# Keeping 28 of 49 blocks of x in SBUF from the first stage to the attention's end, and accumulating transposes there

## The edit

`start_sums` loads x of the first 28 blocks into a lasting tile (`kept`). `finish_messages` reads x there and writes x1 over it; x1 is still stored to the table in DRAM. `finish_attention` reads x1 there and puts the turned sum in the same place. The turned sums of blocks 28 to 33 stay in a second tile (`kept_late`), as they did. The two accumulating products with the identity become two accumulating transposes, in all 49 blocks. TensorE's loop over the 28 blocks is written out in both stages (`fixed=True`). In `attend`, three tiles of the branch that does not run share storage with others.

```diff
+        self.kept = sb("kept", [P, self.EARLY, BLOCK])            # EARLY = 28, in Graph
 # start_sums, load
-                    sp.dma_start(x_in[b][:, :], rows_of(g.x, n * BLOCK)).then_inc(x_loaded[b], 16)
+                    sp.dma_start(block_of(g, kept, n, x_in[b]), rows_of(g.x, n * BLOCK)).then_inc(x_loaded[b], 16)
+            over_early_blocks(g, eng, body, fixed=True)            # TensorE
+def over_early_blocks(g, eng, body, fixed=False):
+    for first, end, kept in kept_ranges(g, late=False):
+        for i in range(first, end) if fixed and kept else loop(eng, first, end):
+            body(i * 2, i, 0, False, kept)
+            body(i * 2 + 1, i, 1, False, kept)
+    body(g.BLOCKS - 1, g.BLOCKS // 2, 0, True, NOT_KEPT)
 def block_of(g, kept, n, buffer):
-    return g.kept[:, bass.ds(n, 1), :].rearrange("p a c -> p (a c)") if kept else buffer[:, :]
+    if kept == KEPT:
+        return g.kept[:, bass.ds(n, 1), :].rearrange("p a c -> p (a c)")
+    if kept == KEPT_LATE:
+        return g.kept_late[:, bass.ds(n - g.EARLY, 1), :].rearrange("p a c -> p (a c)")
+    return buffer[:, :]
 # finish_messages
                 sp.dma_start(sums_in[b][:, :], rows_of(g.sums[0], n * BLOCK)).then_inc(s["sums_loaded"][b], 16)
+                if kept:
+                    return
...
-                dve.scalar_tensor_tensor(out=total[b][:, :], in0=sums_in[b][:, :], scalar=0.0, in1=x_in[b][:, :],
+                dve.scalar_tensor_tensor(out=total[b][:, :], in0=sums_in[b][:, :], scalar=0.0,
+                                         in1=block_of(g, kept, n, x_in[b]),
...
+                x1_rows = block_of(g, kept, n, x1[b])
...
-                act.wait_ge(s["x1_stored"][b], i * 16)
+                if not kept:
+                    act.wait_ge(s["x1_stored"][b], i * 16)
...
-                    last_row = act.activation(x1[b][:, row], total[b][:, row], ACT.Identity,
+                    last_row = act.activation(x1_rows[:, row], total[b][:, row], ACT.Identity,
...
-                pool.dma_start(rows_of(g.x1_table, n * BLOCK), x1[b][:, :]).then_inc(s["x1_stored"][b], 16)
+                pool.dma_start(rows_of(g.x1_table, n * BLOCK), block_of(g, kept, n, x1[b])
+                               ).then_inc(s["x1_stored"][b], 16)
 # finish_attention
                 sp.dma_start(sums_in[b][:, :], rows_of(g.attn_sums, n * BLOCK)).then_inc(s["sums_loaded"][b], 16)
+                if kept:
+                    return
...
-                pe.wait_ge(s["x1_loaded"][b], i * 16 + 16)
+                if not kept:
+                    pe.wait_ge(s["x1_loaded"][b], (i - g.EARLY // 2) * 16 + 16)
...
-                        pe.matmul(to, x1_in[b][:, at:at + D], g.ident[:, :], start=True, stop=False)
-                        mm = pe.matmul(to, mean_v[b][:, at:at + D], g.ident[:, :], start=False, stop=True)
+                        pe.matmul(to, x1_rows[:, at:at + D], g.ident[:, :], start=True, stop=False,
+                                  is_transpose=True)
+                        mm = pe.matmul(to, mean_v[b][:, at:at + D], g.ident[:, :], start=False, stop=True,
+                                       is_transpose=True)
```

More of the change, by code:

```diff
@@ L57 @@
 CLIP = 5.0
+NOT_KEPT, KEPT, KEPT_LATE = range(3)
 def rows_of(table, first, n=BLOCK, rows=ROWS):
@@ L130, in __init__ @@
         self.TAIL_PARTS = (self.N - (self.BLOCKS - 1) * BLOCK) // ROWS
-        self.RESIDENT = min(34, self.BLOCKS - 3)
+        self.EARLY = 28
+        self.RESIDENT = 34
         self.TAIL_EDGES = self.E - 3 * self.QUARTER - (self.GROUPS - 2) * P
@@ L137, in __init__ @@
         self.SPARE_ROWS = self.NP
+        assert self.EARLY % 2 == 0 and self.RESIDENT % 2 == 0
+        assert self.EARLY < self.RESIDENT < self.BLOCKS - 1
         assert self.N % ROWS == 0 and self.BLOCKS % 2 == 1 and self.BLOCKS > 2
@@ L460, in _, with load @@
         def _(sp):
-            def load(i, b, last=False):
-                n = i * 2 + b
+            def load(n, i, b, last, kept):
                 sp.wait_ge(x_turned[b][1], i)
@@ L470, in load, with body @@
                 else:
-                    sp.dma_start(x_in[b][:, :], rows_of(g.x, n * BLOCK)).then_inc(x_loaded[b], 16)
[L473 to L476, removed]
+                    sp.dma_start(block_of(g, kept, n, x_in[b]), rows_of(g.x, n * BLOCK)).then_inc(x_loaded[b], 16)
+            over_early_blocks(g, sp, load)
         @block.tensor
         def _(pe):
-            def body(i, b, last=False):
-                n = i * 2 + b
+            def body(n, i, b, last, kept):
+                x_rows = block_of(g, kept, n, x_in[b])
                 pe.wait_ge(x_loaded[b], i * 16 + 16 * (len(pieces) if last else 1))
@@ L487, in body @@
                         at = (4 * h + r) * D
-                        mm = pe.transpose(ps_turn[h][:, r * P:(r + 1) * P], x_in[b][:, at:at + D], g.ident[:, :])
+                        mm = pe.transpose(ps_turn[h][:, r * P:(r + 1) * P], x_rows[:, at:at + D], g.ident[:, :])
                     mm.then_inc(x_turned[b][h], 1)
@@ L497, in body @@
                     mm.then_inc(projected[h], 1)
[L499 to L502, removed]
+            over_early_blocks(g, pe, body, fixed=True)
         @block.scalar
@@ L1186, in over_blocks, with kept_ranges @@
     body(g.BLOCKS - 1, g.BLOCKS // 2, 0, True)
-def over_kept_blocks(g, eng, body):
[L1191 to L1196, removed]
-def block_of(g, kept, n, buffer):
-    return g.kept[:, bass.ds(n, 1), :].rearrange("p a c -> p (a c)") if kept else buffer[:, :]
+def kept_ranges(g, late=True):
+    ends = [(g.EARLY // 2, KEPT), (g.BLOCKS // 2, NOT_KEPT)]
+    if late:
+        ends.insert(1, (g.RESIDENT // 2, KEPT_LATE))
+    first = 0
+    for end, kept in ends:
+        yield first, end, kept
+        first = end
+def over_early_blocks(g, eng, body, fixed=False):
[4 more added lines that the diff above has]
+    body(g.BLOCKS - 1, g.BLOCKS // 2, 0, True, NOT_KEPT)
+def over_kept_blocks(g, eng, body):
+    for first, end, kept in kept_ranges(g):
+        for i in loop(eng, first, end):
+            body(i * 2, i, 0, False, kept)
+            body(i * 2 + 1, i, 1, False, kept)
+    body(g.BLOCKS - 1, g.BLOCKS // 2, 0, True, NOT_KEPT)
+def block_of(g, kept, n, buffer):
+    if kept == KEPT:
[3 more added lines that the diff above has]
+    return buffer[:, :]
 def row_statistics(g, dve, s, total, stats, moments, n):
@@ L1236, in _, with load @@
         def _(sp):
-            def load(n, i, b, last):
+            def load(n, i, b, last, kept):
                 sp.wait_ge(s["residual_added"][b], i)
@@ L1244, in load, with body @@
                                  ).then_inc(s["x_loaded"][b], 16)
-            over_blocks(g, sp, load)
+            over_early_blocks(g, sp, load)
         @block.vector
         def _(dve):
-            def body(n, i, b, last):
+            def body(n, i, b, last, kept):
                 dve.wait_ge(s["sums_loaded"][b], i * 16 + 16)
-                dve.wait_ge(s["x_loaded"][b], i * 16 + 16 * (len(pieces) if last else 1))
+                if not kept:
+                    dve.wait_ge(s["x_loaded"][b], (i - g.EARLY // 2) * 16 + 16 * (len(pieces) if last else 1))
                 dve.wait_ge(s["normed"][b], i)
-                dve.scalar_tensor_tensor(out=total[b][:, :], in0=sums_in[b][:, :], scalar=0.0, in1=x_in[b][:, :],
+                dve.scalar_tensor_tensor(out=total[b][:, :], in0=sums_in[b][:, :], scalar=0.0,
+                                         in1=block_of(g, kept, n, x_in[b]),
                                          op0=ALU.max, op1=ALU.add).then_inc(s["residual_added"][b], 1)
@@ L1266, in body @@
                                          op1=ALU.mult).then_inc(s["shifts_ready"], 1)
-            over_blocks(g, dve, body)
+            over_early_blocks(g, dve, body)
         @block.scalar
         def _(act):
-            def body(n, i, b, last):
+            def body(n, i, b, last, kept):
+                x1_rows = block_of(g, kept, n, x1[b])
                 act.wait_ge(s["row_moments"], n + 1)
@@ L1278, in body, with store @@
                 act.wait_ge(s["shifts_ready"], n + 1)
-                act.wait_ge(s["x1_stored"][b], i * 16)
+                if not kept:
+                    act.wait_ge(s["x1_stored"][b], i * 16)
                 for r in range(ROWS):
                     row = slice(r * D, (r + 1) * D)
-                    last_row = act.activation(x1[b][:, row], total[b][:, row], ACT.Identity,
+                    last_row = act.activation(x1_rows[:, row], total[b][:, row], ACT.Identity,
                                               bias=minus_mean[:, r, :], scale=inverse[:, r, :])
                 last_row.then_inc(s["normed"][b], 1)
-            over_blocks(g, act, body)
+            over_early_blocks(g, act, body)
         @block.gpsimd
         def _(pool):
-            def store(n, i, b, last):
+            def store(n, i, b, last, kept):
                 pool.wait_ge(s["normed"][b], i + 1)
```

(45 more changed lines are left out.)

## The program it belongs to

```python
# h after three rounds of message passing
x1 = _layernorm(x + h)
# wV, Z: sums over edges of exp(score) * V and of exp(score)
h_attn = wV / (Z[:, :, None] + ATTN_EPS)
y = batch_norm(x1 + h_attn, gamma1, beta1)
z = batch_norm(y + relu(y @ W1 + b1) @ W2 + b2, gamma2, beta2)
out = _layernorm(x1 + z)
```

## The kernel as it stood

| what | value |
|---|---|
| median of 3 runs | 5385.8 us (5380.78 to 5386.93) |
| profiled execution: own time, span | 5395.43 us, 5393.9 us |
| PE, DVE, ACT, POOL busy, share of the span | 86%, 55%, 34%, 59% |
| `finish_messages`, 3420 to 3490 us | DVE 54.01 us, ACT 50.98 us, DMA share 0.89, 316 GB/s |
| `finish_attention`, 4580 to 4650 us (first 34 blocks) | PE 64.96 us (555 matmuls), DVE 55.64 us, clock 1.00, DMA share 0.80, 265 GB/s |
| its end, 4710 to 4740 us (blocks behind the 34th) | PE 7.67, 8.05, 7.78 us of each 10, clock 1.00, 1.00, 0.83, DMA share 0.98, 0.92, 0.93 |
| `finish_output`, 5150 to 5394 us | PE 89.07 us (368 transposes), clock 0.50 |

### Its profile

How to read it: one execution, slowest core, us unless ns; L and a number is a source line. 1 busy time by engine, 2 the same in 40 slices (tenths; PEclk the granted TensorE clock), 3 DMA queues, 4 the chain that set the end, 5 groups by cost and what they waited for, 6 DMA issues and landing times. The chain is left out here.

```text
span 5393.9 us, 119789 instructions
## 1 busy us (share of the span) xinstructions
PE 4628.8 (86%) x30208; PEld 3752.2 (70%) x30208; DVE 2941.7 (55%) x8276; ACT 1842.7 (34%) x3788; POOL 3159.4 (59%) x3430
## 2 busy tenths in 40 slices
PE   7799999977999999889999998009999997989933
PEld 7677777766777777677777776008888886854422
DVE  3355554533554555334554544766666675755577
ACT  2222222222222222232222222654444443223388
POOL 1488888832888888417888886117888885000001
PEclk9899999999999999999999999559999998999955
DMA  8799999977888888787888887879999997830357
GB/s 274 222 200 200 200 199 202 199 214 255 171 170 169 171 171 169 169 299 165 169 171 171 169 170 143 317 262 198 204 204 203 204 205 172 270 129 0 113 195 248
DMA packets 730867, 1043.10 MB, mean 193 GB/s; under 512 B 99257, under 2 KB 553366, under 8 KB 730806
## 3 DMA queue, kind: packets, MB, share of 16 engines
q0 software_dynamic: 315568, 455.80, 42.9%
q1 hardware_dynamic: 411862, 585.50, 37.0%
q10 hardware_dynamic: 3376, 1.12, 0.1%
HBM read 660.90 MB, written 381.12 MB: 193 GB/s over the span
## 5 line engine op out<-in xcount | busy, mean ns | idle before, releaser
L734 POOL DMA_DIRECT2D sums<-window_sums_m x1176 | 1082.5, 1412 | 156.5 <-issue 75.7
L666 POOL DMA_INDIRECT gathered_m<-sums,numbers_m x784 | 779.5, 994 | 260.9 <-issue 239.5
L1081 ACT COPY window_sums_m<-ps_sum_m 128x512 f32<-128x512 f32 x588 | 315.7, 589 | 1408.1 <-PE ps_sum_m L1022 1403.3
L1008 PE MATMUL ps_turn_m<-target_row_m,windows_m 128*128 128x128 f32 x4704 | 625.1, 276 | 0.0
L964 PE MATMUL ps_msg_m<-Wm2n_sb,hidden_m 128*128 128x128 f32 x4704 | 579.8, 276 | 2.7 <-issue 2.7
L1008 PEld LDWEIGHTS ps_turn_m<-target_row_m,windows_m 128*128 128x128 f32 x4704 | 576.3, 193 | 0.0
L1022 PE MATMUL ps_sum_m<-messages_m,spread_m 128*128 128x128 f32 x4704 | 573.6, 275 | 2.4 <-DVE messages_m L1136 2.4
L950 PE MATMUL ps_hidden_m<-turned_m,Wm_sb 128*128 128x512 f32 x1176 | 554.0, 593 | 0.0
L954 PE MATMUL ps_hidden_m<-turned_m,Wm_sb 128*128 128x512 f32 x1176 | 552.6, 592 | 0.0
L1022 PEld LDWEIGHTS ps_sum_m<-messages_m,spread_m 128*128 128x128 f32 x4704 | 548.9, 192 | 2.9 <-DVE messages_m L1136 2.9
L964 PEld LDWEIGHTS ps_msg_m<-Wm2n_sb,hidden_m 128*128 128x128 f32 x4704 | 547.2, 191 | 5.1 <-ACT hidden_m L1062 5.1
(11 more groups left out here) (167 smaller groups left out, 7474.5 us busy)
## 6 DMA issues: line engine op xcount, KB each, us to landing
offsets_m<-offset_table SPq DMA_DIRECT2D x294, 256.0 KB
sums<-window_sums_m POOLq DMA_DIRECT2D x588, 128.0 KB
sums<-window_sums_m POOLq DMA_DIRECT2D x294, 192.0 KB
sums_in_u<-sums SPq DMA_DIRECT2D x98, 512.0 KB
sums<-new_sums_u POOLq DMA_DIRECT2D x98, 512.0 KB, 4.6
windows_m<-sums SPq DMA_DIRECT2D x392, 128.0 KB
windows_m<-sums SPq DMA_DIRECT2D x196, 192.0 KB
attn_sums<-zeros SPq DMA_DIRECT2D x99, 272.0 KB, 3.3
```

What stands on the lines that cost most here:

```text
L666: pool.indirect_dma_start(out=into, out_offset=None, in_=table, in_offset=bass.IndirectOffsetOnAxis(ap=index, axis=0)).then_inc(s["gathere ...
L734: pool.dma_start(window_of(table, bases[j], j), rows_in, accum_op=ALU.add).then_inc(s["scattered"][b][j], 16)
L1008: mm = pe.matmul(to, windows[b][:, FIRST[j] + c, :], target_row[b][:, FIRST[j] + c, :], start=(c == 0), stop=(c == SPANS[j] - 1))
L1081: last = act.copy(window_sums[b][:, 4 * u:4 * u + 4, :].rearrange("p c f -> p (c f)"), ps_sum[u][:, :])
```

## Timing with the edit

The edit saved 0.87% of the run time.

The changed kernel takes 5338.61 us (median of 4 runs, 5335.18 to 5341.22) beside 5386.36 us for the kernel before on the same chip (median of 4, 5380.78 to 5387.27). The ratio is 0.9913, with a 95% interval of 0.9901 to 0.9926: 47.75 us less.

The account below looks back on a forecast made before the run. In finish_attention TensorE and the load of x1 were to give way to VectorE, in finish_messages VectorE's chain was to stay; 7 + 12 + 2 - 2 = 19 us won, for 5367 us, 8 times in 10 between 5352 and 5380.

Parts of the forecast that it names:

- the main mechanism: finish_attention, 28 blocks: without the load of x1 and with 16 transposes for 32 passes, TensorE needs 2.1 us and VectorE bounds.
- blocks 34 to 48: finish_attention, blocks behind 28 to 33: bound by the DMA engines (shares 0.92 to 0.98), so they stay as they are.
- the stage's new time per block: finish_attention, 28 blocks: from 4.03 us to VectorE's 3.2 us busy, about 3.5 with gaps; 0.43 us won each, 12 in all.
- The clock: finish_attention: TensorE, idle a third of the time, may get the low clock (0.50 in finish_output), 3.9 us for 16 transposes.
- Blocks 28 to 33: finish_attention, the blocks after the 28 kept ones: they gain 1 or 2 us.
- The forecast of 7 us: finish_messages, 28 blocks: 4.86 us a block against VectorE's staying chain of 4.55; some 0.25 us won each.
- What was feared on the other side: Both stages: written-out TensorE code arrives late, stalling 56 blocks by about 0.6 us each, 34 us, for 5400 us.
- a loop more: Some stages: one more loop exit, together with TensorE's longer code, costs 2 us.

## Review

### Why the prediction was wrong

**Main cause.** The kernel is 47.75 us faster above all because `finish_attention` lost its two nearest limits at once: its time fell by 37.3 us, from 215.2 to 177.9, in the profiled executions. The products on TensorE held a block at 3.73 us when they alone were left standing, and the loads at 3.59 us when the transposes alone were made; with both gone VectorE's work holds it, at 3.13 us. Before, a block took 4.06 us, more than any of the three: the load of x1 into a buffer is issued only when TensorE has turned the block in it, so that the two partly follow one another (this is read from the code and not measured by itself). With x kept but the products left, the stage won 11.0 us; with transposes but the loads left, 20.7 us. The direction was forecast rightly, and so was the main mechanism, TensorE and the load giving way to VectorE; the size was not: 19 us were predicted. Of the 28.75 us missed, some 14 lie in the 28 blocks, 8 in blocks 34 to 48 and 5 in `finish_output`.

**The step that failed: the stage's new time per block.** The prediction took VectorE's 3.2 us busy time, added 0.3 us for gaps to come to 3.5 us, and took off a little more for a lower TensorE clock, so that 0.43 us a block or 12 us came out. Measured were 3.13 us, a gain of 0.93 us in each of 28 blocks, 26 us. There were no such gaps to add: with VectorE busy 68.19 us of 70, its wait for ScalarE's copy of the turned sum, 10.4 us in 70 before, was gone, since TensorE and the copies finish while VectorE works on the next block. Even the busy time was below the 3.2 us taken over from before: it fell to 3.05 us a block (68.19 us for 22.4 blocks), as the two batch statistics of a block, 0.69 us each when they ran apart, took 1.28 us one upon the other. A gap seen while another engine bounds belongs to that bound and goes with it.

**The clock.** The prediction feared that TensorE, idle for a third of the time, would be granted the low clock, as in the last stage, where it was 0.50 (1.2 GHz). In the stretch from 4560 to 4630 us it was 1.00 (2.4 GHz) throughout, with TensorE busy 43.98 us of 70, and there too it does nothing but transposes. Behind the 34th block it was 0.83, and the blocks gained all the same.

**Blocks 34 to 48.** They were taken as bound by the DMA engines, on shares of 0.92 to 0.98 in a few slices of 10 us, and given no gain. They went from 4.88 to 4.35 us each, some 8 us in all. Over the whole stretch the DMA share before was 0.85 at 305 GB/s, and after the change 0.95 at 344 GB/s: the engines had room. The windows view of before (time, busy us and instructions of PE, PEld, DVE, ACT and POOL, clock, DMA share, GB/s):

```profile
4706.00:4774.00 68.00, 55.21 (x443) 53.20 (x442) 43.17 (x67) 16.19 (x28) 7.47 (x14) 0.95 0.85 305
```

In this stage the load of the next x1 into a buffer waits until TensorE has turned the block in it, so faster turning lets the loads start earlier. With x kept and the products left these blocks took 4.74 us, with the transposes alone 4.61 us, so more of the gain comes with the transposes; that it is the earlier release of the buffers is argued from the order of the waits and was not tried by itself. Blocks 28 to 33 won 0.59 us each, some 3.5 us where 1 or 2 were forecast.

**`finish_messages`.** The forecast of 7 us came near the 5.9 us that the stage lost, but by luck. It set a block's 4.86 us against VectorE's chain of 4.55 us and gave the difference, 0.31 us, to the spared load. In the line it read, that difference is VectorE's turn of the loop (0.32 us idle, with no load named), which no spared load takes away; after the change the turn took 0.42 us. The 28 blocks went from 4.87 to 4.71 us, 4.2 us in all. Loading x again cost 2.8 us of that; the rest fits the stores of x1, for which ScalarE waited 11.4 us in these blocks before and not at all after, while VectorE's wait for ScalarE's square root fell from 15.5 to 10.9 us. The forecast did not speak of this wait, and it was not tried by itself.

**What was feared on the other side.** It was feared that TensorE's written-out code would arrive late and stall 56 blocks by 0.6 us each, a figure that rests on no row. In the 28 blocks of `finish_attention` TensorE had no unnamed wait. In those of `start_sums` it had one of 1.8 us; the two other traced kernels with this code had 3.2 and 4.4 us there, the two without it none. So there were one or two stalls that only the written-out code shows, not 56; that they are late code is not shown. `start_sums` took 187.5 us where it had taken 187.1 (193.0 us in the kernel with the longest of these waits, on the other chip), and a loop more cost `feed_forward` 0.8 us at most.

**A gain outside the forecast.** `finish_output`, whose work per block is the same, lost 5.3 us. It took 245.6 to 245.8 us in all three kernels with the change's code (the change; without its transposes; with x loaded again) and 251.1 and 251.4 us in the two without it. In the chain of waits VectorE's turn of the loop costs 0.44 us over a plain step before (idle 0.64 against 0.20) and 0.21 us after (0.41 against 0.20); 0.23 us in each of 23 turns is 5.3 us.

### What to carry to other kernels

When one limit is lifted, look at where the next ones stand, each by itself: here 3.73, 3.59 and 3.13 us lay so close that either half of the change alone won 11 or 21 us in the stage and both won 37. Take the new bound as the busy time of the engine that will hold it; gaps that it shows while another engine bounds should be added only if their releaser stays slow (here 3.2 us of busy time stood against 3.13 measured). Before a gap is booked as a gain, read what ended it: a loop's turn stays when a load goes. And a DMA share near 1 in single slices does not make the DMA engines the bound: ask what each load waits for before it may start.

### What the runs showed of the hardware

A float32 product with an identity goes down as two TensorE instructions, and an accumulating transpose as one: 784 and 392 in the traces of before and after for the same 392 calls on `mean_v`. The timeline of before, TensorE alone, and then that of after:

```profile
4601.69 0.39 PE L1808 MATMUL ps_turn_y<-ident,x_in_y 128*128 128x128 f32 x2
4601.92 0.39 PE L1809 MATMUL ps_turn_y<-ident,mean_v_y 128*128 128x128 f32 x2
4602.14 0.39 PE L1808 MATMUL ps_turn_y<-ident,x_in_y 128*128 128x128 f32 x2
```
```profile
4600.07 0.27 PE L1841 MATMUL ps_turn_y<-ident,mean_v_y 128*128 128x128 f32 x1
4600.18 0.27 PE L1839 MATMUL ps_turn_y<-ident,kept 128*128 128x128 f32 x1
4600.29 0.27 PE L1841 MATMUL ps_turn_y<-ident,mean_v_y 128*128 128x128 f32 x1
```

From one start to the next it is 0.22 us for a product and 0.11 us for a transpose, a factor of two, and adding the second transpose to the first in PSUM costs no more than a plain one, whose mean duration in `start_sums` was 273 ns, like the 273 ns here. The Trainium skill, TensorE: Matmul & The Clock Gate, section Terms, calls the transpose mode four times faster for float32. The trace does not agree for this pair: it shows a factor of two.

The same loop of the same instructions cost VectorE different times at its turn, as the code ahead of it grew. The timeline of VectorE in `finish_output` before, and then after; the bracket is the idle time:

```profile
5187.26 0.17 DVE L2093 SCALAR_TENSOR_TENSOR minus_mean_o<-moments_o,inverse_o 128x8 f32<-128x8 f32 x1
5188.06 1.29 DVE L2086 TENSOR_TENSOR total_o<-ps_turn_o,x_in_o 128x512 f32<-128x512 f32 x2 [0.64 <-DVE minus_mean_o L2093]
```
```profile
5181.57 0.17 DVE L2124 SCALAR_TENSOR_TENSOR minus_mean_o<-moments_o,inverse_o 128x8 f32<-128x8 f32 x1
5182.15 1.29 DVE L2117 TENSOR_TENSOR total_o<-ps_turn_o,x_in_o 128x512 f32<-128x512 f32 x2 [0.41 <-DVE minus_mean_o L2124]
```

Before, the chain of waits shows 0.23 and 0.17 us of unnamed issue between the branch and the next addition, after 0.14 and 0.05 us. The Trainium skill, Advanced Engine Details and Errata, section Control Flow Timing, gives about 108 ns for a compare-and-branch and 51 ns for an unconditional one. The idle time over a plain step, 0.44 and 0.21 us, is more than that in both kernels. That the place of the loop in the code makes the difference is a guess that fits all five traced kernels (251.1 and 251.4 us for the stage in the two with the old code, 245.6 to 245.8 in the three with the new); it was not tried by itself.

In `finish_attention` after the change TensorE does nothing but transposes. Its clock was 0.50 in the first blocks (4545 to 4550 us), rose to 1.00 within them (1.00 from 4552 us on), and stayed at 1.00 from 4560 to 4630 us with TensorE busy 43.98 us of 70, in bursts of 1.9 us with about 1.2 us between. It was 0.50 all through the last stage, where it was busy 95.06 us of 246 even at that lower level.
